# Decoder layer on one core: the maxima of self attention sent by DMA, and the head of the next stage moved into its last slots

## The chip, the cores and the metric

One core of a Trainium2 chip runs one program. Its engines are TensorE (matmuls; "PE" in the profile, its weight loads "PEld"), VectorE (DVE), ScalarE (ACT), GpSimd (POOL) and SyncE (SP), which here only issues DMAs. The metric is the device time of one execution in microseconds.

## What is computed

One post-norm decoder layer on x of shape (4, 512, 128). Three sublayers, each followed by a sum and a layer norm without affine part:

```python
# 16 heads of 64, batches of 512 rows
q, k, v = x Wq + bq, x Wk + bk, x Wv + bv
attn = softmax(causal(q k^T / 8)); x = layernorm(x + concat(attn v) @ Wo + bo)
# 16 heads of 8, 77 context rows per batch
q, k, v = x Wq^T, ctx Wk^T, ctx Wv^T
x = layernorm(x + concat(softmax(q k^T / sqrt(8)) v) @ Wo^T)
# one 128x128 product with x and the kernel rounded to fp8 (e4m3)
x = layernorm(x + (fp8(bf16(x) / s_in) @ fp8(kernel / s_k)) * s_in * s_k + bias)
```

## The kernel before, in words

The program has two stages with a barrier between them: `self_attention` and `rest_of_layer`. They share the eight banks of PSUM (`banks`, 512 columns each) and `attn_t`, which holds the transposed attention output of all pairs of heads.

**Self attention** goes over 32 units (UNITS): v = batch × 8 + pair of heads. TensorE, ScalarE, VectorE and GpSimd each have a function `slot(u)`, called for u from −2 to 32, and in slot u work for four units is interleaved: the scores of unit u, the maxima and values of unit u + 1, the q and k projections of unit u + 2, and the sums and the weighing of unit u − 1. The order of calls within `slot` is each engine's order of work. Engines meet by semaphores that count units (or units times 3 for groups). Products that need precision are three products of high and low halves (`q_hi`, `q_lo`, ...).

The softmax needs each row's maximum before the scores are exponentiated. TensorE computes q k^T a first time with q stationary (`maxima`, L108, banks 2 and 3, in three FILLS), VectorE reduces each fill to one column (`maxima`, L312, into `neg_max`), and the column has to become a row, because the scores are kept transposed (keys on partitions). Before, TensorE transposes `neg_max` against an identity at the slot's end (`rows`, L138, 8 matmuls into banks 2 and 3), and ScalarE copies the result to `shift` (L261) at the beginning of the next slot. `scores` (L124) then computes three products per tile and adds the row by a product of `ones_r` with `shift` (L129). The scores of a unit go through banks 0 and 1 in three GROUPS: key tile 0 (512 columns), tile 1 (384), tiles 2 and 3 (256 + 128). After each group ScalarE takes the exponential (L255), and GpSimd masks the diagonal blocks (L370) and adds the tiles (L388, L395, L397) for the row sums. A slot later TensorE makes the sums (L149, L151) and the weighing (L158, banks 6 and 7), ScalarE takes the logarithm and the exponential of it (L283, L287), and VectorE refines the reciprocal and writes `attn_t` (L338, L342, L346). VectorE also makes the low halves of q and k (L321). SP issues all loads at the start (L408 to L417), the constants of the second stage (`later`) last.

**The second stage** has a written-out order per engine of small pieces: `y(b)` output projection (L575, 64 matmul instructions), `add`, `stats`, `power`, `scale` of the layer norms, `t` and `x` and `u` and `o` and `r` transposes (L546), `q(b)` (L587), `m(b, k)` the scores for maxima (L596, read by VectorE at L867, eight per batch), `s(b, k)` the scores (L615, four per batch), `p` the weighing (L626), `z` and `f` (L548). `USES` lists the order in which pieces use each of five bank places; `claim`, `wait_filled` and `wait_taken` follow from it. Ahead of the pieces TensorE does `bias()` (b_v times Wo, L555), `y(0)`, and `context()` (the context's keys L562 and values L566). VectorE adds b_o, rounds the FFN weights to fp8 (`rounding`, L801 to L805, and L908), and makes `kx_lo` (L912); ScalarE makes `kx_hi` (L740); GpSimd adds the bias to x (L778), which SP loads at the stage's start (L525). TensorE waits for `fk_out`, `sel_out` and `vx_out` behind `context()`.

## Time and profile before

| | |
|---|---|
| Median of 2 runs | 461.64 us (460.3 and 462.98) |
| Profiled execution | 464.28 us |
| Its span, first to last instruction | 461.8 us |
| Mean granted TensorE clock | 0.95 of full speed |

Times in the rows are microseconds from the span's start, unless marked ns. In a timeline a row is: start, duration (of merged ones: from the first's start to the last's end), engine, line, operation, output and inputs, shapes, and how many; in brackets, how long the engine had been idle and what ended that. "x2" of the matmuls is the pair of heads, which run side by side on the two halves of the array. Matmuls are pipelined, so a duration is longer than the distance to the next start; the distance is the pace.

### The profile page before, as it was taken

The page shows a single profiled execution, that of the slowest core. Times are in us where ns is not written, and L with a number is a line of the kernel's source. Part 1 is how long each engine was busy: PE and PEld are TensorE (multiplying, and loading weights), DVE is VectorE, ACT ScalarE, POOL GpSimd, SP SyncE. Part 2 cuts the span into 40 slices and gives each one's busy share as a digit, 9 for nine tenths or more (in the row PEclk, how much of TensorE's full clock was granted, in tenths as well). Part 3 has the DMA queues.
Part 4 walks back from the last instruction along what each step waited for, and adds up shares of the span by engine and source line. Part 5 has one row for each costly group of instructions (what it writes and reads, how often), then busy time and mean ns, then how long its engine had stood idle before and what let it go on. Part 6 is the DMA issues. An engine that isn't in the chain of part 4 may idle for free. (4 is left out here: it accounts for less than half of the span.)

```text
span 461.8 us, 10048 instructions
## 1 busy us (share of the span) xinstructions
PE 406.6 (88%) x3954; PEld 290.6 (63%) x3954; DVE 306.7 (66%) x907; ACT 253.9 (55%) x370; POOL 236.8 (51%) x302
## 2 busy tenths in 40 slices
PE   3789999999999999999999999987798977898831
PEld 1577677777776776777677767654796734453320
DVE  1557877777777778777777777733254483376697
ACT  2257666766776677667656766642101136688631
POOL 2367865665566556655655665563516120033564
PEclk9889999999999999999999999999989888999955
DMA  7300000000000000000000000000200000000001
GB/s 249 110 2 1 1 2 2 2 1 1 1 2 1 1 1 3 2 1 1 1 1 3 1 1 1 1 1 6 87 1 1 1 0 1 1 1 0 2 23 68
DMA packets 4558, 6.87 MB, mean 15 GB/s; under 512 B 1440, under 2 KB 2976, under 8 KB 4384
## 3 DMA queue, kind: packets, MB, share of 16 engines
q1 hardware_dynamic: 4512, 6.24, 4.0%
q8 instruction: 31, 0.51, 0.5%
q14 instruction: 15, 0.12, 0.1%
HBM read 5.19 MB, written 1.05 MB: 14 GB/s over the span
## 5 line engine op out<-in xcount | busy, mean ns | idle before, releaser
L312 DVE CUSTOM_DVE_ANT_0 unused<-banks,neg_mask 128x512 bf16<-128x512 f32 (+3 forms) x256 | 112.6, 486 | 44.1 <-PE banks L108 44.0
L255 ACT ACTIVATE probs<-banks 128x768 f32<-128x768 f32 (+1 forms) x96 | 84.8, 884 | 58.2 <-PE banks L129 58.2
L370 POOL TENSOR_SCALAR_AFFINE_SELECT probs<-probs 128x256 f32<-128x256 f32 x128 | 50.8, 409 | 110.8 <-ACT probs L255 108.1
L158 PE MATMUL banks<-probs,v_nat 128*64 128x256 f32 (+3 forms) x512 | 74.4, 432 | 0.0
L158 PEld LDWEIGHTS banks<-probs,v_nat 128*64 128x64 f32 x512 | 37.1, 137 | 46.0 <-issue 40.8
L388 POOL TENSOR_TENSOR p_sum<-probs 128x768 f32<-128x768 f32 x32 | 58.6, 1831 | 2.7
L762 POOL TENSOR_TENSOR rstd<-var_e,halves 128x4 f32<-128x4 f32 x12 | 12.7, 1056 | 81.6 <-DVE var_e L843 81.6
L124 PE MATMUL banks<-q_hi,k_hi 64*128 64x512 f32 (+3 forms) x256 | 46.2, 357 | 2.9 <-ACT probs L255 2.9
L129 PE MATMUL banks<-shift,ones_r 64*128 64x512 f32 (+3 forms) x256 | 45.4, 351 | 0.0
L321 DVE SCALAR_TENSOR_TENSOR q_lo<-banks,bias_qk,q_hi 128x512 fp32r<-128x512 f32 x32 | 24.0, 750 | 29.2 <-ACT q_hi L277 29.2
L395 POOL TENSOR_TENSOR p_sum<-p_sum,probs 128x512 f32<-128x512 f32 x32 | 40.9, 1279 | 2.7
L124 PE MATMUL banks<-q_lo,k_hi 64*128 64x512 f32 (+3 forms) x256 | 42.0, 324 | 0.0
L124 PE MATMUL banks<-q_hi,k_lo 64*128 64x512 f32 (+3 forms) x256 | 41.8, 322 | 0.0
L261 ACT CAST shift<-banks 128x512 fp32r<-128x512 f32 x32 | 18.8, 587 | 40.3 <-PE banks L138 40.3
L108 PE MATMUL banks<-k_hi,q_hi 64*128 64x512 f32 (+3 forms) x256 | 37.2, 326 | 1.6 <-DMA attn_t<-w_qkv 1.6
L703 ACT ACTIVATE p_t<-banks 77x1024 f32<-77x1024 f32 x32 | 30.9, 1015 | 13.9 <-PE banks L615 13.9
L867 DVE TENSOR_REDUCE top<-banks 128x8 f32<-128x616 f32 x32 | 24.4, 793 | 18.9 <-PE banks L596 18.9
L575 PE MATMUL banks<-wo_s,attn_t 128*128 128x128 f32 x256 | 32.6, 294 | 3.0 <-POOL vx L787 2.5
L575 PEld LDWEIGHTS banks<-wo_s,attn_t 128*128 128x128 f32 x256 | 32.1, 210 | 3.5 <-issue 2.7
L200 PE MATMUL banks<-x_hi,w_hi 64*128 64x512 f32 x128 | 27.0, 416 | 7.3 <-DMA ident_r<-ident_f 6.4
L338 DVE TENSOR_TENSOR banks<-banks,r_near 128x512 f32<-128x512 f32 x32 | 22.4, 699 | 16.0 <-ACT r_near L287 12.0
L129 PEld LDWEIGHTS banks<-shift,ones_r 64*128 64x128 f32 x256 | 24.7, 189 | 11.5 <-ACT shift L261 11.4
(121 smaller groups left out, 849.5 us busy)
## 6 DMA issues: line engine op xcount, KB each, us to landing
attn_t<-w_qkv SPq DMA_DIRECT2D x1, 1344.0 KB, 8.2
attn_t<-xT SPq DMA_DIRECT2D x4, 256.0 KB, 8.5
x_s<-x_nat SPq DMA_DIRECT2D x1, 1024.0 KB, 6.1
out<-y_out SPq DMA_DIRECT2D x4, 256.0 KB, 2.0
wo_s<-wo SPq DMA_DIRECT2D x1, 512.0 KB, 7.8
neg_mask<-causal SPq DMA_DIRECT2D x1, 256.0 KB, 3.1
w_x_s<-w_x SPq DMA_DIRECT2D x1, 256.0 KB, 7.0
attn_t<-w_qkv SPq DMA_DIRECT2D x1, 192.0 KB, 2.3
```

Of the source, the lines that this page charges most:

```text
L108: last = mm(mx[:, h, at:at + n], q_hi[HALF[h], v % 3, i * T:(i + 1) * T], k_hi[HALF[h], v % 3, 0:n], start=True, stop=True)
L124: mm(st[:, h, at:at + n], k[HALF[h], par, ks], q[HALF[h], par, j * T:S], start=(c == 0), stop=False)
L129: last = mm(st[:, h, at:at + n], ones_r[HALF[h], :], shift[HALF[h], v % 2, j * T:S], start=False, stop=True)
L158: last = mm(o_ps[HALF[h], j * T:S], v_nat[:, v // 2 % 2, j, v % 2, HALF[h]], p_of(v, j, h, 0, S - j * T), start=(j == 0), stop=(j == NT - 1))
L200: last = mm(aux[qk], w[HALF[h], qk, p, :], x[HALF[h], xs], start=(part == 0 and c == 0), stop=(part == 1 and c == 2))
L255: nc.scalar.activation(probs[:, v % 2, AT[j]:AT[j] + 2 * n].rearrange("p (h s) -> p h s", h=2), st[:, :, 0:n], ACT.Exp, scale=D ** -0.5).t ...
L312: last = V.tensor_tensor_reduce(out=unused[:, h, at:at + n], in0=mx[:, h, at:at + n], in1=neg_mask[:, S - n:S], scale=-1.0, scalar=3.0e38, ...
L370: return nc.gpsimd.affine_select(out=blk, in_=blk, compare_op=ALU.is_ge, fill=0.0, base=0, pattern=pattern + [[1, T]], channel_multiplier=-1)
L388: nc.gpsimd.tensor_tensor(acc[:, :, :], heads(0, T, S), heads(1, 0, S - T), ALU.add).then_inc(added, 1)
L395: nc.gpsimd.tensor_tensor(acc[:, :, T:], acc[:, :, T:], heads(2, 0, 2 * T), ALU.add).then_inc(added, 1)
L575: last = mm(dst[:, i * T:(i + 1) * T], attn_t[:, p, at:at + T], wo_s[:, p, :], start=(p == 0), stop=(p == PAIRS - 1))
L703: nc.scalar.activation(p_t[:, k, 2 * half:2 * half + 2, :], place[bank][0:C, :, :], ACT.Exp, scale=DK ** -0.5).then_inc(taken[bank], 1)
```

## The change

**Maxima.** `rows`, its identity `ident_r` and ScalarE's copy are gone. `neg_max` holds one column per unit, head and tile, and SP sends each column of 128 numbers by one DMA into one row of `shift` (rows 0 and 64; the others are zeroed once): 2, 2 and 4 DMAs behind the three fills, 256 in all. Each fill and parity of unit has its own semaphore. TensorE waits for the first two fills ahead of the first group's `ones` product and for the third ahead of the second group's; VectorE waits for the DMAs of two units earlier before it overwrites `neg_max`. `maxima` no longer waits for `shift`.

**Groups** go in the reverse order: tiles 2 and 3, then 1, then 0. GpSimd's selects and additions follow: four selects as before, and four additions (512, 256, 256, 512 columns over both heads) for three (768, 512, 256).

**Loads.** The twelve constants are issued one after each unit's rows from unit 1, x_nat after unit 13.

**Moved pieces.** FFN weights: VectorE in slot 27, ahead of the last three operations of the slot. Bias product and context keys: TensorE in slot 30, with VectorE's addition there and ScalarE's `kx_hi` at the end of slot 30 ahead of its logarithm; `kx_lo` in VectorE's slot 31. y(0) and y(1): in quarters of eight products in slots 31 and 32, into banks 4 and 5. x plus bias: batch 0 at the head of GpSimd's slot 31, the others behind its last slot. `halves` is set in the first stage.

**Second stage.** It starts with y(0) and y(1) marked filled, then the context's values. The single-bank places are banks 4 and 5 and a new USES list goes with it. The wait for `vx_out` is in the first `p`. Orders on all engines were written anew; TensorE's begins:

```python
# before, after bias(), y(0), context()
y(1); y(2); t(0); t(1); q(0); m(0, 0); m(0, 1); m(0, 2); m(0, 3); m(0, 4); y(3); q(1); t(2); m(0, 5)
# after, after context() (values only)
y(2); t(0); y(3); q(0); t(1); m(0, 0); m(0, 1); m(0, 2); m(0, 3); q(1); m(0, 4); m(0, 5); t(2); m(0, 6)
```

The pieces ahead of the first s(0, 0) are otherwise the same; VectorE has sixteen m ahead of it in both.

The core of the diff:

```diff
-        GROUPS = (((0, 0),), ((1, 0),), ((2, 0), (3, 256)))
+
+        GROUPS = (((2, 0), (3, 256)), ((1, 0),), ((0, 0),))
...
+        def rows_of(v, k):
+
+            return 32 * len(FILLS[k]) * (v // 2 + 1)
...
                 if k == 0:
                     pe.wait_ge(qh_out, v + 1)
                     pe.wait_ge(kh_out, v + 1)
-                    if v:
-                        pe.wait_ge(rows_out, v)
                 if v or k:
                     pe.wait_ge(max_out, 3 * v + k)
                 for i, at in FILLS[k]:
@@ -123,24 +148,16 @@
...
-                    if g == 0:
-                        pe.wait_ge(rows_out, v + 1)
+                    if (j, at) == GROUPS[g][0] and g < 2:
+                        for f in ((0, 1), (2,))[g]:
+                            pe.wait_ge(rows_in[f][v % 2], rows_of(v, f))
                     for h in (0, 1):
                         last = mm(st[:, h, at:at + n], ones_r[HALF[h], :], shift[HALF[h], v % 2, j * T:S],
                                   start=False, stop=True)
                 last.then_inc(st_done, 1)
 
-            def rows(v):
-
-                pe.wait_ge(max_out, 3 * v + 3)
-                for i in range(NT):
-                    for h in (0, 1):
-                        last = nc.tensor.transpose(mx[:, h, i * D:(i + 1) * D], neg_max[HALF[h], v % 2, i, :],
-                                                   ident_r[HALF[h], HALF[h]])
-                last.then_inc(rows_done, 1)
-
             def sums(v):
-                pe.wait_ge(summed, v + 1)
+                pe.wait_ge(added, 4 * v + 4)
...
+            def bias():
+
+                pe.wait_ge(later_in, LOADS)
+                pe.wait_ge(ql_out, UNITS)
+                for p in range(PAIRS):
+                    last = mm(aux[0][:, 0:E], bv_s[:, p:p + 1].broadcast_to([128, 128]), wo_s[:, p, :],
+                              start=(p == 0), stop=(p == PAIRS - 1))
+                last.then_inc(bias_done, 1)
+
+            def context_keys():
+                pe.wait_ge(kl_out, UNITS)
+                mm(aux[1][:, 0:B * C], wx_s[:, 1, :], ctx_s[:, :, :].rearrange("p b k -> p (b k)"),
+                   start=True, stop=True).then_inc(keys_done, 1)
+
+            def project_out(b, i):
+
+                if i == 0:
+                    pe.wait_ge((bias_out, keys_out)[b], 1)
+                    pe.wait_ge(o_out, (b + 1) * PAIRS)
+                at = b * S + i * T
+                for p in range(PAIRS):
+                    last = mm(aux[b][:, i * T:(i + 1) * T], attn_t[:, p, at:at + T], wo_s[:, p, :],
+                              start=(p == 0), stop=(p == PAIRS - 1))
+                last.then_inc(y_done, 1)
+
             def slot(u):
                 if has(u):
                     scores(u, 0)
@@ -211,8 +253,13 @@
                     maxima(u + 1, 0)
                 if has(u + 2):
                     project(u + 2, 0)
+                if u == LAST - 1:
+                    bias()
+                    context_keys()
                 if has(u + 1):
                     values(u + 1, 0)
+                if u == LAST:
+                    project_out(0, 0)
                 if has(u):
                     scores(u, 1)
                 if u == -2:
@@ -223,15 +270,24 @@
                     values(u + 1, 1)
                 if has(u + 2) and u > -2:
                     project(u + 2, 1)
+                if u == LAST:
+                    project_out(0, 1)
                 if has(u):
                     scores(u, 2)
                 if has(u + 1):
                     maxima(u + 1, 2)
+                if u == LAST:
+                    project_out(0, 2)
+                if u == LAST + 1:
+                    project_out(0, 3)
+                    project_out(1, 0)
+                    project_out(1, 1)
                 if has(u - 1):
                     sums(u - 1)
                     weigh(u - 1)
-                if has(u + 1):
-                    rows(u + 1)
+                if u == LAST + 1:
+                    project_out(1, 2)
+                    project_out(1, 3)
 
...
                 if has(u):
-                    act.wait_ge(rows_done, u + 1)
-                    nc.scalar.copy(shift[:, u % 2, :].rearrange("p (i h q) -> p h i q", i=NT, h=2),
-                                   mx[:, :, 0:2 * T].rearrange("p h (i q) -> p h i q", i=NT)).then_inc(rows_out, 1)
                     exponentials(u, 0)
...
+                if u == LAST - 1:
+                    act.wait_ge(keys_done, 1)
+                    for k in range(4):
+                        last = nc.scalar.activation(
+                            kept["kx_hi"][:, :, k, :], aux[1][:, 0:B * C].rearrange("p (b k) -> p b k", b=B),
+                            ACT.Copy, scale=mask_s[:, k:k + 1])
+                    last.then_inc(keys_hi_out, 1)
...
             def maxima(v, k):
-                if k == 0 and v >= 2:
-                    dve.wait_ge(rows_done, v - 1)
+                if v >= 2:
+                    dve.wait_ge(rows_in[k][v % 2], rows_of(v - 2, k))
...
                         last = V.tensor_tensor_reduce(
                             out=unused[:, h, at:at + n], in0=mx[:, h, at:at + n], in1=neg_mask[:, S - n:S], scale=-1.0,
-                            scalar=3.0e38, op0=ALU.add, op1=ALU.min, accum_out=neg_max[:, v % 2, i, h * D:h * D + 1])
+                            scalar=3.0e38, op0=ALU.add, op1=ALU.min, accum_out=neg_max[:, v % 2, h, i:i + 1])
                 last.then_inc(max_out, 1)
...
@@ -328,10 +389,16 @@
                     maxima(u + 1, 1)
                 if has(u + 2):
                     low_half(u + 2, 0)
+                if u == LAST - 1:
+                    total_bias()
                 if has(u + 1):
                     maxima(u + 1, 2)
                 if has(u + 2):
                     low_half(u + 2, 1)
+                if u == LAST - 4:
+                    ffn_weights()
+                if u == LAST:
+                    keys_low()
...
+            def total_bias():
+                dve.wait_ge(bias_done, 1)
+                V.tensor_tensor(kept["bias_bc"][:, :], aux[0][:, 0:E], bo_s[:, :], ALU.add).then_inc(bias_out, 1)
+
+            def keys_low():
+                dve.wait_ge(keys_hi_out, 1)
+                for k in range(4):
+                    last = V.scalar_tensor_tensor(
+                        out=kept["kx_lo"][:, :, k, :], in0=aux[1][:, 0:B * C].rearrange("p (b k) -> p b k", b=B),
+                        scalar=mask_s[:, k:k + 1], in1=kept["kx_hi"][:, :, k, :].bitcast(f32), op0=ALU.mult, op1=ALU.subtract)
+                last.then_inc(keys_out, 1)
...
+            def ffn_weights():
+
+                dve.wait_ge(later_in, LOADS)
...
+                V.tensor_copy(kept["neg_sel"][:, :, :], sel_s[:, :].unsqueeze(2).broadcast_to([128, 4, C])).then_inc(prep, 1)
+                dve.wait_ge(prep, 3)
+                V.tensor_scalar(fk_v[:, :], fk_s[:, :], kept["sc_r"][:, 1:2], None, ALU.mult).then_inc(prep, 1)
+                dve.wait_ge(prep, 4)
+                for n, step in enumerate(rounding(V, fk_v[:, :], fk_m[:, :], i32, ALU)):
+                    step().then_inc(prep, 1)
+                    dve.wait_ge(prep, 5 + n)
+                V.tensor_tensor(kept["fkq"][:, :], fk_v[:, :], fk_m[:, :], ALU.add).then_inc(prep, 1)
...
-                for j in (0, 1):
-                    pool.wait_ge(exp_out, 3 * u + j + 1)
-                    causal(heads(j, 0, T), [[0, 2]]).then_inc(masked, 1)
-                pool.wait_ge(masked, 3 * u + 2)
+                if u == LAST:
+                    add_bias(0)
+                pool.wait_ge(exp_out, 3 * u + 1)
+                causal(heads(2, 0, T), [[0, 2]])
+                causal(heads(3, 0, T), [[0, 2]]).then_inc(masked, 1)
+                pool.wait_ge(exp_out, 3 * u + 2)
+                causal(heads(1, 0, T), [[0, 2]]).then_inc(masked, 1)
+                pool.wait_ge(masked, 3 * u + 1)
                 if u >= 2:
                     pool.wait_ge(sum_done, u - 1)
-                nc.gpsimd.tensor_tensor(acc[:, :, :], heads(0, T, S), heads(1, 0, S - T), ALU.add).then_inc(added, 1)
+                nc.gpsimd.tensor_tensor(acc[:, :, T:], heads(1, T, 3 * T), heads(2, 0, 2 * T), ALU.add).then_inc(added, 1)
+                pool.wait_ge(added, 4 * u + 1)
+                nc.gpsimd.tensor_tensor(acc[:, :, 2 * T:], acc[:, :, 2 * T:], heads(3, 0, T), ALU.add).then_inc(added, 1)
                 pool.wait_ge(exp_out, 3 * u + 3)
-                for j in (2, 3):
-                    last = causal(heads(j, 0, T), [[0, 2]])
-                last.then_inc(masked, 1)
-                pool.wait_ge(masked, 3 * u + 3)
-                pool.wait_ge(added, 2 * u + 1)
-                nc.gpsimd.tensor_tensor(acc[:, :, T:], acc[:, :, T:], heads(2, 0, 2 * T), ALU.add).then_inc(added, 1)
-                pool.wait_ge(added, 2 * u + 2)
-                nc.gpsimd.tensor_tensor(acc[:, :, 2 * T:], acc[:, :, 2 * T:], heads(3, 0, T), ALU.add).then_inc(summed, 1)
+                causal(heads(0, 0, T), [[0, 2]]).then_inc(masked, 1)
+                pool.wait_ge(masked, 3 * u + 2)
+                nc.gpsimd.tensor_tensor(acc[:, :, 0:T], heads(0, T, 2 * T), heads(1, 0, T), ALU.add).then_inc(added, 1)
+                pool.wait_ge(added, 4 * u + 2)
+                nc.gpsimd.tensor_tensor(acc[:, :, T:], acc[:, :, T:], heads(0, 2 * T, S), ALU.add).then_inc(added, 1)
+
+            def add_bias(b):
...
+            def rows(v):
+
+                if v >= 2:
+                    sp.wait_ge(st_done, 3 * (v - 1))
+                for k, fill in enumerate(FILLS):
+                    sp.wait_ge(max_out, 3 * v + k + 1)
+                    for i, _ in fill:
+                        for h in (0, 1):
+                            sp.dma_start(shift[h * D:h * D + 1, v % 2, i * T:(i + 1) * T].bitcast(f32),
+                                         neg_max[:, v % 2, h, i:i + 1].bitcast(f32)).then_inc(rows_in[k][v % 2], 16)
+
+            sp.wait_ge(filled, 1)
+            for v in range(UNITS):
+                rows(v)
+                for dst, src in later[v - 1:v] if v else ():
+                    sp.dma_start(dst, src).then_inc(later_in, 16)
+                if v == len(later) + 1:
+                    sp.dma_start(kept["x_s"][:, :, :, :], x_nat).then_inc(x_nat_in, 16)
...
+            for b in range(EARLY):
+                pe.sem_inc(filled[BANK[f"y{b}"][0]], 1)
             context()
-            pe.wait_ge(fk_out, 1)
-            pe.wait_ge(sel_out, 1)
-            pe.wait_ge(vx_out, 2)
...
```

## Rows read from the trace of the kernel before

**Rows 1.** Busy time by stretch: start:end, length, engines, PEclk, DMA share, GB/s
```profile
100.00:140.00 40.00, 40.00 (x416) 28.59 (x414) 31.59 (x97) 27.03 (x41) 24.84 (x33) 1.00 0.01 1
```

**Rows 2.** Timeline of one slot, 191 to 201 us
```profile
191.65 0.44 PE L149 MATMUL banks<-probs,ones 128*64 128x128 f32 x4
...
193.20 0.08 DVE L312 DVE_READ_ACCUMULATOR2_ANT neg_max<- 128x1 f32 x1
...
194.82 0.47 PE L138 MATMUL banks<-ident_r,neg_max 64*128 64x64 f32 x8
...
195.09 0.48 PE L124 MATMUL banks<-q_hi,k_hi 64*128 64x512 f32 x2
...
195.41 0.40 PE L124 MATMUL banks<-q_lo,k_hi 64*128 64x512 f32 x2
...
195.53 0.69 DVE L346 SCALAR_TENSOR_TENSOR attn_t<-banks,r_neg 128x512 f32<-128x512 f32 x1
195.64 0.40 PE L124 MATMUL banks<-q_hi,k_lo 64*128 64x512 f32 x2
...
196.30 0.40 PE L108 MATMUL banks<-k_hi,q_hi 64*128 64x512 f32 x2
...
196.85 0.69 DVE L312 CUSTOM_DVE_ANT_0 unused<-banks,neg_mask 128x512 bf16<-128x512 f32 x1
...
198.08 0.08 DVE L312 DVE_READ_ACCUMULATOR2_ANT neg_max<- 128x1 f32 x1
...
198.40 0.34 PE L108 MATMUL banks<-k_hi,q_hi 64*128 64x384 f32 x2
...
199.63 0.29 PE L124 MATMUL banks<-q_hi,k_hi 64*128 64x256 f32 x2
...
200.50 0.39 PE L108 MATMUL banks<-k_hi,q_hi 64*128 64x256 f32 x4
...
200.82 0.44 PE L149 MATMUL banks<-probs,ones 128*64 128x128 f32 x4
```

**Rows 3.** Timeline of SP's DMA issues
```profile
8.62 0.50 SPq L417 DMA_DIRECT2D row_mask_s<-row_mask  x1
9.16 0.52 SPq L417 DMA_DIRECT2D row_sel_s<-row_sel  x1
```

**Rows 4.** DMA issues: queue, count, size, us from issue to landing
```profile
out<-y_out SPq DMA_DIRECT2D x4, 256.0 KB, 2.0
...
row_mask_s<-row_mask SPq DMA_DIRECT2D x1, 2.0 KB, 6.6
row_sel_s<-row_sel SPq DMA_DIRECT2D x1, 2.0 KB, 6.3
```

**Rows 5.** The page's costliest groups: GpSimd's addition of 512 columns
```profile
L395 POOL TENSOR_TENSOR p_sum<-p_sum,probs 128x512 f32<-128x512 f32 x32 | 40.9, 1279 | 2.7
```

**Rows 6.** Timeline around the barrier and in the second stage
```profile
304.75 0.46 PE L138 MATMUL banks<-ident_r,neg_max 64*128 64x64 f32 x8
...
321.63 2.02 PE L555 MATMUL banks<-wo_s,b_v_s 128*128 128x128 f32 x16 [1.65 <-PEq L23]
...
356.95 9.04 PE L575 MATMUL banks<-wo_s,attn_t 128*128 128x128 f32 x64
...
366.03 0.69 DVE L825 TENSOR_TENSOR r_s<-banks,x_s 128x512 f32<-128x512 f32 x1 [6.75 <-PE banks L575]
...
368.15 2.20 DVE L867 TENSOR_REDUCE top<-banks 128x8 f32<-128x616 f32 x3
...
377.75 0.46 PE L615 MATMUL banks<-q_hi,kx_hi 32*77 32x512 f32 x4 [0.18 <-DVE top L867]
```

**Rows 7.** The chain that ended last: y(0)
```profile
324.16 7.41 PE banks L575 x64
```

**Rows 8.** Timeline of VectorE's FFN weights: the first and the last of ten
```profile
324.19 0.17 DVE L901 RECIPROCAL sc_r<-scales_s 128x2 f32<-128x2 f32 x1
...
326.42 0.32 DVE L909 CAST neg_sel<-row_sel_s 128x308 fp32r<-128x308 f32 x1
```

190 lines of the change are left out of this document (76 added, 114 removed), and 10 rows, old and new, of the table USES.

## The prediction, written before the changed kernel was run

> **What bounds the kernel now.** I read the busy table by stretches first. In the 40 us from 100 to 140 us TensorE is busy for all 40 us at full clock, VectorE for 31.6, ScalarE for 27.0, GpSimd for 24.8 and the DMA engines for almost nothing [rows 1]. So self attention, which is two thirds of the span, goes at TensorE's pace, but VectorE is at 79% and could become the bound soon. The second view is the timeline of one slot [rows 2]. From one start of the sums to the next it is 200.82 − 191.65 = 9.17 us. TensorE's marks in it are: sums at 191.65, transposes of the maxima at 194.82, first score group at 195.09, the three fills of maxima at 196.30, 198.40 and 200.50. The third view is the start and end of the second stage [rows 6, 7]: it begins at 321.63, the first s(0,0) starts at 377.75, and 461.8 is the end of the span. In those 56 us TensorE works through y(0) to y(3) almost alone.
>
> **The slot: what goes.** Between the transposes and the first score group lie 0.27 us, which disappear with the transposes. The first group (four pairs of 512 columns) lasts from 195.09 to 196.30, 1.21 us. Four clean pairs of this size take 0.23 us each (195.41 to 195.64), 0.93 in all. The other 0.28 us are a start after an unfinished operand and the wait for ScalarE's copy of the maxima into `shift`. Now the small group (tiles 2 and 3) goes first; it took from 199.63 to 200.50, 0.87 us [rows 2]. The large group goes last at 0.93. So a slot loses 0.27 + 0.28 = 0.55 us and takes perhaps 0.05 back in scatter: 0.50 us, giving 8.67. ScalarE also loses a 0.59 us copy per slot, worth nothing since it isn't the bound. Thirty slots have all these parts (units 0 to 29): **−15.0 us**.
>
> Does anything else come due first? VectorE's loop: the last of the three operations after r_near ends at 195.53 + 0.69 = 196.22, and the first maxima then start at 196.85 and end at 198.16 [rows 2]. In the new slot TensorE has the first fill ready 0.27 + (1.21 − 0.87) = 0.6 us earlier, so VectorE starts it at about 196.25, just as it becomes free, and ends at 197.6. TensorE asks for that bank at 198.40 − 0.6 = 197.8. It holds by 0.2 us, so VectorE is next in line but not yet late. The large exponential now ends the slot; its successor on TensorE is 4 us off, while before it stood right in front of the second group. GpSimd's additions become four (512, 256, 256, 512 columns) for three (768, 512, 256), at 1.28 us for 512 [rows 5]; after the last exponential it needs one select and two additions, about 2.5 us, and the sums ask for them some 7 us later. No cost.
>
> **The maxima by DMA.** Eight transfers per unit, each of 128 elements of 4 bytes from 128 partitions into one row. Queued behind them on SP are the next fills' rows, and one constant per unit in units 1 to 12 (x_nat after 13). Two questions: does the queue keep up, and does the last one land in time? SP issued row_mask and row_sel, 128 rows of 16 bytes each, 0.54 us apart [rows 3], and they landed at 8.62 + 6.6 and 9.16 + 6.3, 0.24 us apart [rows 3, 4]. Eight in a slot are then between 1.9 us and 4.3 us of an 8.67 us slot. No row shows a read of 4 bytes or 128 writes into one partition. From above, if the elements went through one engine instead of sixteen, one transfer would be 16 × 0.24 = 3.8 us; from below 0.24. I take 0.47, the issue spacing, since the nearest rows have the same number of pieces.
> Landing: the last fill ends at 193.28, 1.63 us after the sums begin [rows 2], about 1.5 in the new slot. Four transfers follow, the last issued at 1.5 + 0.1 + 3 × 0.47 = 3.0. The output transfers landed 2.0 us after issue [rows 4], so it lands at 5.0. It is wanted by the `ones` product of the second group: 3.17 (sums and weighing, 191.65 to 194.82) + 0.87 + 1.9 (from the first fill at 196.30 to 0.2 before the second at 198.40) = 5.94. It is hidden as long as a landing takes up to 2.9 us. If that cover is gone, each further 0.1 us costs 31 × 0.1 = 3.1 us.
> A rule speaks against this. The Trainium skill, "DMA: Bandwidth & Descriptors", section "Rules for kernel authors", says that a strided last dimension becomes one descriptor per element, and its section "Bandwidth" gives a floor of about 10.5 ns per packet for the other kind of DMA queue. An estimate from that page would be 128 × 10.5 ns = 1.34 us a transfer, 10.8 us a slot, and a kernel at about 500 us; this case's 0.24 us between two landings of 128 pieces disagrees with it, for pieces of 16 bytes.
>
> **FFN weights in slot 27.** In the old place they span 324.19 to 326.74 on VectorE, 2.55 us [rows 8], beside TensorE's y(0), so they cost nothing. In slot 27 they stand ahead of the three operations that free banks 6 and 7 (values of unit 29 wait for `o_out`) and of the next maxima. VectorE has 0.2 us to spare in that loop, so TensorE waits: **+2.3 us**. The other way, if the idle time of VectorE elsewhere in the slot takes half of it, it is 1.2.
>
> **Slots 30 to 32.** From the transposes at 194.82 to the last ones at 304.75 there are twelve slots of 9.16 us, so slot 30, without projections, was no shorter: it waited for exponentials [rows 2, 6]. New: 8.67, less the two project parts (six pairs of 0.23, 1.4), plus bias 2.02 [rows 6] and keys 0.54: 9.85, **+0.7**. ScalarE's four kx_hi and VectorE's kx_lo lie beside it. From 304.75 to 321.63 it was 16.9 us. New, TensorE's work alone: scores 0.87 + 0.7 + 0.93 = 2.5; sums and weighing 2 × 3.17 = 6.3; two y at 7.41 [rows 7] = 14.8; 0.5 for the ending: 24.1, **+7.2**. The waits for exponentials vanish under the projections.
> The second stage thus starts at 321.6 − 15.0 + 2.3 + 0.7 + 7.2 = 316.8.
>
> **Second stage.** Before, 377.75 − 321.63 = 56.1 us to s(0,0). After: value matmuls 1.0 (eight, half of the bias's sixteen, [rows 6]), y(2) 7.4, a transposition 0.6, y(3) between 7.4 and the 9.0 of its run at a lower clock [rows 6, 7], say 8.2, and 0.4 of gaps: 17.6. Then VectorE is the bound. It needs 2.1 for sum and statistics of batch 3 (366.03 to 368.15), and 16 maxima must be done before s(0,0), at 2.20/3 = 0.73 us [rows 6], 11.7. Before, five of them lay in the shadow ahead of y(3); now none does. Two q_lo are 1.4 and bank waits 0.8 (what was left over between 366.03 and 377.6): 16.0. So s(0,0) starts 33.7 us into the stage, **−22.4**. The bias product, k, the FFN weights, y(0), y(1), the wait for x_nat and for vx are all gone from this path; late next are VectorE's maxima. From s(0,0) on, 84.1 us as before; reordered banks and pieces there I cost at zero, with ±3.
>
> **Sum.** 316.8 + 33.7 + 84.1 = 434.6 us of span, 27.2 below 461.8. That execution took 464.28 against a median of 461.64 (460.3 and 462.98), so I set the change off against the median: 461.64 − 27.2 = **434.4 us**.
>
> **Rivals.**
> (A) As forecast, 434.4, own range 427 to 442: 0.68.
> (B) The landing of the rows takes the place of the removed copy. Were it 3.5 us instead of 2.0, TensorE would wait 0.6 us at the second group of each slot, 31 × 0.6 = 18.6: 453. For: the 2.0 is that of stores in large pieces, and no row shows a landing of 4-byte pieces; against: the 0.9 us of cover. 0.10.
> (C) The DMA queue is the bound, which ends slower. The place is SP's queue of eight element-wise transfers; from 8.67/8 = 1.08 us per transfer it sets the slot, and from 1.19 us (27.2 us spread over 31 slots is 0.88) the whole kernel is slower than before. At 1.3 us a slot is 10.4: 434.4 + 31 × 1.73 = 488. For: nothing in the trace shows 4-byte pieces into one partition. Against: 0.24 us for the nearest kind. 0.09. (The skill's price above would make it this rival, from that page's figure.)
> (D) VectorE becomes the bound and gives part of the gain back: its maxima start 0.2 us late in each slot (6 us), and before s(0,0) it needs 4 us more: 444. For: 79% busy and 0.2 us of slack; against: the sum above just holds. 0.13.
>
> **Numbers.** A measurement of this kernel tells about 2% from no change, so faster means below 452.4. A, D and a third of B are faster: 0.83. The rest of B and the mild edge of C are within 2%: 0.08. Slower: 0.09. The range takes A whole and D, and B up to the point where the gain of the slots is lost: 425 to 455.
>
> **What would show it.** The starts of the sums 8.6 to 8.8 us apart in 100 to 260 us; no wait of the `ones` product (L129's place) for a DMA; landings of the rows under 2.9 us; VectorE's maxima of fill 0 with almost no idle time ahead; a single longer slot (about 11 us) near unit 27; the second stage starting near 317, its first s(0,0) 34 us later, and 84 us from there. The forecast is wrong if landings pass 2.9 us, if slots stay at 9.1, or if s(0,0) comes later than 38 us into the stage.

## The result: the time, and the profile after

The changed kernel takes 451.65 us (median of 11 runs, 449.05 to 453.28), the kernel before 464.95 us (10 runs, the two known ahead among them). The ratio of the runs is 0.9721, 95% interval 0.968 to 0.9762: 2.8% faster, 13 us. The forecast was faster by 27.2 us. The sign was right and 451.65 lies in the stated range; over half of the gain did not come. The profiled execution took 452.47 us with a span of 450.4, where 434.6 had been worked out. So 15.8 us of span have to be found. Some runs of the last two experiments fell in a slower state of the chip and are left out of their ratios.

First the busy table of 100 to 140 us, the stretch of [rows 1], after the change:

```profile
100.00:140.00 40.00, 39.01 (x394) 28.19 (x392) 31.68 (x92) 23.88 (x36) 24.18 (x36) 1.00 0.09 4
```

TensorE was busy for all of the 40 us before; now it is idle for one of them, at the same full clock, and the DMA share went from 0.01 to 0.09. TensorE still sets the pace, yet something new makes it wait. The summary of waits (engine, line, what for: us in all, times, longest) between 20 and 300 us names it:

```profile
ACT probs L312 <- PE banks L155: 111.8, 63, 4.1
...
PEld banks L155 <- DMA shift<-neg_max: 9.5, 11, 1.5
PE banks L155 <- DMA shift<-neg_max: 6.0, 10, 1.2
...
PE banks L194 <- DVE attn_t L413: 2.6, 1, 2.6
```

ScalarE's and GpSimd's large waits cost nothing, since they don't set the pace. The two rows on TensorE do: L155 is the `ones` product (L129 before), and ten times it stood for a DMA of the maxima, 6.0 us together; L194, the values, stood once for 2.6.

One slot in which this happens, 187 to 197 us, as [rows 2] are of before:

```profile
187.22 0.44 PE L166 MATMUL banks<-probs,ones 128*64 128x128 f32 x4
...
188.73 0.08 DVE L373 DVE_READ_ACCUMULATOR2_ANT neg_max<- 128x1 fp32r x1
...
190.38 0.39 PE L149 MATMUL banks<-q_hi,k_hi 64*128 64x256 f32 x2
...
192.31 0.68 DVE L373 CUSTOM_DVE_ANT_0 unused<-banks,neg_mask 128x512 bf16<-128x512 f32 x1
...
193.05 0.34 PE L149 MATMUL banks<-q_hi,k_lo 64*128 64x384 f32 x2
...
193.78 0.45 PE L155 MATMUL banks<-shift,ones_r 64*128 64x384 f32 x2 [0.39 <-DMA shift<-neg_max]
...
196.48 0.33 PE L166 MATMUL banks<-probs,ones 128*64 128x128 f32 x2
```

Sums start at 187.22, and the first score group follows at once at 190.38: transposes and copy are gone. VectorE's last column of the third fill is out at 188.73 + 0.08. The second group's last product before the `ones` product starts at 193.05, and `ones` would follow 0.17 later, at 193.22; it starts at 193.78. The slot lasts 196.48 − 187.22 = 9.26 us, of which 0.56 are this wait. Here are the four DMAs of that fill on SP, each view with the landing behind it where the view of the tile gives one:

```profile
188.84 0.47 SPq L532 DMA_DIRECT2D shift<-neg_max  x1
...
188.84 1.11 SPq L532 DMA_DIRECT2D shift<-neg_max  x2
...
189.36 1.25 SPq L532 DMA_DIRECT2D shift<-neg_max  x2
...
190.00 1.24 SPq L532 DMA_DIRECT2D shift<-neg_max  x2
DMA to landing us min/median/max: 2.1/2.6/3.1
```

The issues start at 188.84, 189.36, 190.00 and about 190.65: 0.52 apart for the first pair and 0.64 for the others. The one of 190.00 landed after 2.1 us, the one of 190.65 after 3.1, at about 193.75, and TensorE went on at 193.78. While it was under way, one packet of another queue passed (DMA view of 190.66 to 193.8 us; queue, kind: packets, MB, share):

```profile
q1 hardware_dynamic: 394, 0.00, 6.9%
q8 instruction: 1, 0.02, 1.9%
```

That is a packet of 16 KB of the engines' own code. Of the 191 DMAs of rows issued from 60 to 270 us, 172 landed after 1.9 to 2.4 us; the other 19 took 2.6 to 4.3 us, and in all 19 an instruction packet was in flight. There were 27 such packets in those 210 us, and 40 of the 172 that landed in time had one in flight too, so not each of them makes a landing late. Ahead of 60 us two rows landed late without one (issued at 31.50 and 32.01, 3.1 us each), beside the 512 KB of `wo_s`, which were on their way from 30.81 to 34.78 us.

Four other stretches were longer than forecast. The slot with the FFN weights (VectorE's op at L435, then TensorE's wait and the pace of pairs of 512 columns behind it):

```profile
269.39 1.42 POOL L493 TENSOR_TENSOR p_sum<-p_sum,probs 128x512 f32<-128x512 f32 x1
269.72 1.18 DVE L435 TENSOR_SCALAR fk_v<-ffn_k_s,sc_r 128x128 f32<-128x128 bf16 x1
...
272.75 0.68 DVE L405 TENSOR_TENSOR banks<-banks,r_near 128x512 f32<-128x512 f32 x1
...
274.93 0.39 PE L194 MATMUL banks<-w_hi,x_hi 64*128 64x256 f32 x2 [2.60 <-DVE attn_t L413]
...
277.54 0.63 PE L217 MATMUL banks<-x_lo,w_hi 64*128 64x512 f32 x2
...
277.97 0.63 PE L217 MATMUL banks<-x_hi,w_lo 64*128 64x512 f32 x2
...
280.23 0.44 PE L166 MATMUL banks<-probs,ones 128*64 128x128 f32 x4
```

It goes from 267.04 to 280.23, 13.19 us, where 10.97 were forecast. The row of windows for 276 to 280 us has TensorE's clock (third number from the end) under full speed:

```profile
276.00:280.00 4.00, 4.00 (x28) 3.25 (x26) 1.75 (x7) 2.67 (x4) 2.38 (x3) 0.57 0.08 1
```

And the last slots and the second stage, to be held against [rows 6, 7]:

```profile
300.10 0.44 PE L166 MATMUL banks<-probs,ones 128*64 128x128 f32 x4
...
304.33 2.05 PE L245 MATMUL banks<-wo_s,attn_t 128*128 128x128 f32 x16
...
329.04 1.07 PE L666 MATMUL banks<-w_x_s,ctx_t_s 128*77 128x128 f32 x8 [1.01 <-PEq L42]
...
338.53 7.41 PE L675 MATMUL banks<-wo_s,attn_t 128*128 128x128 f32 x64 [0.35 <-DVE r_s L894]
...
345.98 0.69 DVE L894 TENSOR_TENSOR r_s<-banks,x_s 128x512 f32<-128x512 f32 x1 [5.98 <-PE banks L675]
...
348.11 0.79 DVE L936 TENSOR_REDUCE top<-banks 128x8 f32<-128x616 f32 x1
...
356.30 0.80 DVE L936 TENSOR_REDUCE top<-banks 128x8 f32<-128x616 f32 x1 [0.93 <-PE banks L696]
...
361.50 2.21 DVE L936 TENSOR_REDUCE top<-banks 128x8 f32<-128x616 f32 x3 [0.98 <-PE banks L696]
...
363.63 0.72 PE L715 MATMUL banks<-q_hi,kx_hi 32*77 32x512 f32 x4
```

The second stage begins at 329.04 (forecast 316.8), and s(0,0) stands at 363.63, 34.6 us into it (forecast 33.7, before 56.1). From there it is 86.8 us to the end (before 84.1). TensorE's clock ahead of s(0,0), by the row of windows:

```profile
352.00:364.00 12.00, 11.04 (x40) 5.22 (x42) 9.96 (x15) 2.35 (x4) 0.55 (x1) 0.50 0.00 0
```

### The profile page after: what moved, and what is told of

Same layout as the page of the kernel before. It is cut to its first block and busy times, and to the rows that moved or that the text cites. A ratio compares the mean times of both kernels' runs of the same rounds, so it can differ in the third digit from the quotient of the medians.

```text
span 450.4 us, 9848 instructions
## 1 busy us (share of the span) xinstructions
PE 395.6 (88%) x3698; PEld 279.9 (62%) x3698; DVE 307.3 (68%) x907; ACT 233.8 (52%) x338; POOL 237.8 (53%) x334
## 2 busy tenths in 40 slices
DMA packets 41277, 6.93 MB, mean 15 GB/s; under 512 B 38288, under 2 KB 39696, under 8 KB 41104
## 5 line engine op out<-in xcount | busy, mean ns | idle before, releaser
L155 PE MATMUL banks<-shift,ones_r 64*128 64x256 f32 (+3 forms) x256 | 42.7, 328 | 7.5 <-DMA shift<-neg_max 7.5
L149 PE MATMUL banks<-q_hi,k_hi 64*128 64x256 f32 (+3 forms) x256 | 43.7, 336 | 1.6 <-ACT probs L312 1.6
L149 PE MATMUL banks<-q_lo,k_hi 64*128 64x256 f32 (+3 forms) x256 | 41.9, 322 | 0.0
L149 PE MATMUL banks<-q_hi,k_lo 64*128 64x256 f32 (+3 forms) x256 | 41.6, 320 | 0.0
L485 POOL TENSOR_TENSOR p_sum<-probs 128x512 f32<-128x512 f32 x32 | 41.3, 1290 | 0.0
L405 DVE TENSOR_TENSOR banks<-banks,r_near 128x512 f32<-128x512 f32 x32 | 22.4, 699 | 20.2 <-ACT r_near L348 17.9
L155 PEld LDWEIGHTS banks<-shift,ones_r 64*128 64x128 f32 x256 | 24.6, 187 | 12.6 <-DMA shift<-neg_max 9.5
L149 PEld LDWEIGHTS banks<-q_hi,k_hi 64*128 64x128 f32 x256 | 24.6, 187 | 10.1 <-issue 5.1
L133 PEld LDWEIGHTS banks<-k_hi,q_hi 64*128 64x128 f32 x256 | 24.7, 188 | 8.0 <-issue 2.2
L217 PE MATMUL banks<-x_lo,w_hi 64*128 64x512 f32 x128 | 26.6, 409 | 0.0
```

What stands on the lines that cost most here:

```text
L133: last = mm(mx[:, h, at:at + n], q_hi[HALF[h], v % 3, i * T:(i + 1) * T], k_hi[HALF[h], v % 3, 0:n], start=True, stop=True)
L149: mm(st[:, h, at:at + n], k[HALF[h], par, ks], q[HALF[h], par, j * T:S], start=(c == 0), stop=False)
L155: last = mm(st[:, h, at:at + n], ones_r[HALF[h], :], shift[HALF[h], v % 2, j * T:S], start=False, stop=True)
L217: last = mm(aux[qk], w[HALF[h], qk, p, :], x[HALF[h], xs], start=(part == 0 and c == 0), stop=(part == 1 and c == 2))
L485: nc.gpsimd.tensor_tensor(acc[:, :, T:], heads(1, T, 3 * T), heads(2, 0, 2 * T), ALU.add).then_inc(added, 1)
```

## The experiments

The ratios are each against runs of the kernel before on the same chip; its median was 466.06 us for the first four, 465.8 for the next four and 463.87 for the last two.

**Are the late landings the cause?** If they are, TensorE should stop losing time once each group waits for its own tile alone: tile 0's rows, sent last, are then wanted only by the third group. Kernel e1_split changes the semaphores and nothing else; this is TensorE's side of it:

```diff
-                    if (j, at) == GROUPS[g][0] and g < 2:
-                        for f in ((0, 1), (2,))[g]:
-                            pe.wait_ge(rows_in[f][v % 2], rows_of(v, f))
+                    if (j, at) == GROUPS[g][0]:
+                        for i in ((3, 2), (1,), (0,))[g]:
+                            pe.wait_ge(rows_in[i][v % 2], rows_of(v))
```

> One semaphore pair per key tile instead of one per fill, so that the second group waits for tile 1's two rows only and the last group for tile 0's. Theory (late landings): in the changed kernel a slot is 8.65 us when every row lands in time and 9.1 to 9.7 when the fourth DMA of the last fill lands after 3.0 us or more instead of 2.0; from the sums of unit 0 to those of unit 26 that costs about 6 us, and 0.7 in unit 28. Here tile 1's rows are issued 1.3 us earlier and tile 0's are wanted 2 us later, so all slots from 60 to 260 us should be 8.6 to 8.7 and the kernel 6 to 7 us faster than the changed one (about 445 where that has 451.65). Rival (VectorE's loop or ScalarE sets the long slots, and the DMA named there merely came last): slots of 9.1 and more stay, time within 2 us of the changed kernel.

Measured: 444.55 us (442.52 to 445.04), ratio 0.9533 (0.9471 to 0.9594), span 439.9. Apart from two of 8.97 and 8.96 and one of 9.53, all slots up to the FFN weights last 8.62 to 8.66, and the landings are as late as before (least, median and largest 1.9, 2.0 and 4.3). The waits of the `ones` product that are left (same view and stretch) both stand ahead of 42 us, in the first units:

```profile
PE banks L155 <- DMA shift<-neg_max: 2.4, 2, 1.8
```

So the lateness is the same and, behind the first units, its price is gone: the waits of the second group were a loss of 6.0 us between the first sums and those at the head of the FFN slot (232.1 us in the changed kernel, 226.1 here). The first sums themselves stand 2.2 us earlier here (32.74 against 34.96); in e7_all and e9_best, which have the same semaphores, they stand at 34.06 and 32.55, so what that part is worth is not settled.

The three slots that stay long (sums at 41.37, 111.36 and 180.80) have another cause: TensorE waits there for VectorE's maxima, of which the first shows in the view:

```profile
48.37 0.44 PE L133 MATMUL banks<-k_hi,q_hi 64*128 64x384 f32 x2 [0.66 <-DVE neg_max L374]
```

These are the slots in which VectorE has one more operation than in the others, `x_lo` (1.24, 0.68 and 0.68 us at 45.86, 115.86 and 185.29), right ahead of the first maxima. The kernel before has it too and no longer slot for it. Together the three cost 1.5 us, and the changed kernel has them at the same units: the slot of 187.22 shown above is one, and here it takes 8.96, so of its 0.56 us of waiting only 0.30 was the landing's price.

**FFN weights.** e2_ffn_late moves VectorE's `ffn_weights()` behind its last work of self attention:

```diff
-                if u == LAST - 4:
+                if u == LAST + 1:
                     ffn_weights()
```

> The FFN weights' ten VectorE operations move from slot 27 to slot 32, where VectorE waits 6.6 us for the last unit's sums. Theory: in slot 27 they cost more than their own 2.55 us, since TensorE stands still for 2.6 us behind attn_t, then 0.7 for the maxima, and its clock falls to the lower level from 276 to 280 us; slot 27 should go from 13.2 to 8.7 us and the kernel lose 4.5 us (about 447). Rival (only the length of the chain counts, 2.3 us as forecast): 449.5. Rival (they delay slot 32 as much): no change.

Measured: 447.14 us (446.47 to 448.22), ratio 0.9599 (0.9539 to 0.9658), span 445.4. The slot is 8.65 us long instead of 13.19, which is 4.5, and the waits for DMAs are as they were (6.5 us in 9).

**How much do the DMAs bring?** e3_transposes puts the transposes and ScalarE's copy back and keeps the new group order and all the moved pieces (for want of memory `neg_max` has one buffer, and VectorE never waits for it between 60 and 260 us):

```diff
-                    if (j, at) == GROUPS[g][0] and g < 2:
-                        for f in ((0, 1), (2,))[g]:
-                            pe.wait_ge(rows_in[f][v % 2], rows_of(v, f))
+                    if (j, at) == GROUPS[g][0] and g == 0:
+                        pe.wait_ge(rows_out, v + 1)
...
+            def rows(v):
+                pe.wait_ge(max_out, 3 * v + 3)
+                for i in range(NT):
+                    for h in (0, 1):
+                        last = nc.tensor.transpose(mx[:, h, i * D:(i + 1) * D], neg_max[HALF[h], 0, i, :],
+                                                   ident_r[HALF[h], HALF[h]])
+                last.then_inc(rows_done, 1)
...
+                    act.wait_ge(rows_done, u + 1)
+                    nc.scalar.copy(shift[:, u % 2, :].rearrange("p (i h q) -> p h i q", i=NT, h=2),
+                                   mx[:, :, 0:2 * T].rearrange("p h (i q) -> p h i q", i=NT)).then_inc(rows_out, 1)
```

> The DMA part undone alone: the maxima go through TensorE's eight transposes and ScalarE's copy again (single neg_max, the FFN scratch inside another tile, for want of memory), with the new order of groups and all moved pieces kept. Theory (a slot's gain of 0.5 us comes from transposes and the wait for the copy): slots of 8.65 + 0.27 for the transposes + up to 0.3 for the copy, 8.9 to 9.2 without late landings, so the part is worth 0.25 to 0.55 us in 31 slots less 6.7 lost: the kernel 1 to 10 us slower than the changed one, 453 to 462. In the new order the copy must be there 0.4 us after the transposes, so I expect the upper half, 457. Rival (the gain was the order of the groups): slots of 8.7 to 8.9 and a time at or below 451.

Measured: 467.5 us (466.71 to 468.3), ratio 1.004 (1.0008 to 1.0073), span 465.5: ten us above what I expected. Its slots up to the FFN weights last 9.39 to 9.44 (one 9.52), longer than the 9.17 of before [rows 2], and the wait for the copy stands in nearly all of them (20 to 330 us):

```profile
PEld banks L157 <- ACT shift L331: 14.1, 30, 0.5
PE banks L157 <- ACT shift L331: 8.0, 29, 0.3
```

The products ahead of the first `ones` product are now of 256 columns and not of 512, so they hide less of the copy. So the reverse order pays only together with the DMAs: without them the moved pieces and the new order together are even with before.

**What is a landing worth without cover?** e4_wait_all waits for all three fills ahead of the first `ones` product:

```diff
-                    if (j, at) == GROUPS[g][0] and g < 2:
-                        for f in ((0, 1), (2,))[g]:
+                    if (j, at) == GROUPS[g][0] and g < 1:
+                        for f in (0, 1, 2):
```

> All eight rows are waited for ahead of the first group's ones product, as the old order of groups would need. Theory (landing 2.0 us after issue, the fourth issued 3.4 us after the sums begin): the last row lands 5.45 us after the start of the sums and is wanted at 3.6, so each slot waits 1.8 us, 10.4 to 10.5 in all, and the kernel is about 31 x 1.8 less the 6.7 of stalls it replaces = 50 us slower: near 500. Rival (TensorE catches up, since VectorE and ScalarE wait less afterwards): under 470.

Measured: 523.95 us (523.46 to 524.29), ratio 1.1244 (1.1176 to 1.1312), span 521.4; slots of 10.64 to 10.73 us, and every fourth or fifth of 12.21 to 12.24. Between 20 and 300 us:

```profile
PE banks L155 <- DMA shift<-neg_max: 50.9, 25, 5.9
```

So the wait for the last row, once nothing covers it, costs 2.05 us in a common slot (10.70 less 8.65); 1.8 of it stands in the trace as the wait. In the six slots of 12.2 the wait is no longer than in the others. What is longer is TensorE's own work, because its clock is at the lower level for a part of each of them. In the one from 77.17 to 89.40 (a row of windows, then two products of 384 columns, 0.32 us apart instead of 0.18):

```profile
84.00:88.00 4.00, 4.00 (x34) 3.96 (x32) 2.29 (x8) 1.67 (x3) 1.31 (x4) 0.57 0.06 4
...
85.31 0.60 PE L149 MATMUL banks<-q_lo,k_hi 64*128 64x384 f32 x2
85.63 0.60 PE L149 MATMUL banks<-q_hi,k_lo 64*128 64x384 f32 x2
```

The clock thus makes 1.5 us in each of the six, 9 in all. The kernel lies some 24 us above what I expected: by these, by 0.25 us in each common slot, and by its start, as the first sums stand at 45.02 us instead of 34.96. Why the clock falls in every fourth or fifth slot, while each has the same wait, stays open.

**Control and y.** c0_after is the changed kernel unedited, to stand beside the next three.

> The changed kernel itself, on the same chip as the three beside it: 0.972 of the kernel before, slots of 8.65 us with some ten of 9.1 to 9.8 between them, 34.6 us from the second stage's start to s(0,0), about 87 from there. If the long slots move to other units from one execution to the next, they hang on when code is fetched and not on the unit.

Measured: 451.27 us (450.17 to 452.69), ratio 0.9667 (0.9597 to 0.9737), span 450.3. Up to the FFN weights the long slots are at the same units as in the first trace, with somewhat other lengths; the slot behind the FFN weights takes 8.66 us instead of 9.33. s(0,0) starts at 363.45.

e5_late_y takes y(0) and y(1) out of the last slots and does them at the head of the second stage:

```diff
-                if u == LAST:
-                    project_out(0, 0)
...
             for b in range(EARLY):
-                pe.sem_inc(filled[BANK[f"y{b}"][0]], 1)
+                y(b)
```

> The sixty-four products each of y(0) and y(1) go back to the head of the second stage, ahead of the context's values; the rest is as changed. Theory: in slots 31 and 32 they cost 8.9 us more than before had there, and in the second stage two y were 14.8, so the move is worth about 6 us and this kernel is 6 us slower than the changed one, 457 to 458. Rival (they only fill time that TensorE would have waited for exponentials in either place, and VectorE's maxima set the second stage): within 2 us.

Measured: 455.14 us (452.35 to 456.9), ratio 0.974 (0.9649 to 0.983), span 452.2. Its second stage, with both products ahead of the values:

```profile
317.30 14.53 PE L662 MATMUL banks<-wo_s,attn_t 128*128 128x128 f32 x128 [1.95 <-PEq L42]
331.66 1.04 PE L653 MATMUL banks<-w_x_s,ctx_t_s 128*77 128x128 f32 x8
...
365.73 0.71 PE L702 MATMUL banks<-q_hi,kx_hi 32*77 32x512 f32 x4
```

The stage begins 11.5 us earlier than in c0_after (328.76) and has 14.4 us more to do; s(0,0) comes 2.3 us later. Having the two products in the last slots is worth 2 to 4 us, less than the 6 that I expected; the time alone (ratios of 0.974 and 0.9667 with overlapping intervals) does not tell it from nothing.

**VectorE ahead of s(0,0).** e6_inter computes y(3) in quarters, with q(0) and the first m between them, so that VectorE has maxima to work on while y(3) goes on:

```diff
-            y(2); t(0); y(3); q(0); t(1); m(0, 0); m(0, 1); m(0, 2); m(0, 3); q(1); m(0, 4); m(0, 5); t(2); m(0, 6)
+            y(2); t(0); y3(0); q(0); y3(1); m(0, 0); m(0, 1); m(0, 2); y3(2); m(0, 3); y3(3); t(1); m(0, 4); q(1); m(0, 5); t(2); m(0, 6)
...
-            add(1, 0); stats(1, 0); add(1, 1); stats(1, 1); scale(1, 0); add(1, 2); stats(1, 2); add(1, 3)
-            stats(1, 3); m(0, 0); q(0); m(0, 1); m(0, 2); m(0, 3); m(0, 4); m(0, 5); m(1, 0); m(0, 6); m(1, 1)
+            add(1, 0); stats(1, 0); add(1, 1); stats(1, 1); scale(1, 0); add(1, 2); stats(1, 2); m(0, 0); q(0); m(0, 1)
+            m(0, 2); m(0, 3); add(1, 3); stats(1, 3); m(0, 4); m(0, 5); m(1, 0); m(0, 6); m(1, 1)
```

> y(3) in quarters, with q(0) and the first four m(0,.) between them, and VectorE's first four maxima and q_lo(0) ahead of add(1,3). Theory (VectorE's sixteen maxima behind y(3) set the time to s(0,0)): about 3.6 us of them and the transposition and projection leave the path, s(0,0) comes 30 to 31 us into the stage instead of 34.6, and the kernel is 4 us faster than the changed one (0.963 of before). Rival (the lower clock and the banks set that stretch): 34 to 35 us, within 1 us.

Measured: 450.26 us (449.3 to 451.85), ratio 0.9647 (0.9578 to 0.9716), span 447.3. In it the four first maxima do go into y(3)'s time:

```profile
327.59 1.07 PE L666 MATMUL banks<-w_x_s,ctx_t_s 128*77 128x128 f32 x8 [0.92 <-PEq L42]
...
342.26 0.80 DVE L946 TENSOR_REDUCE top<-banks 128x8 f32<-128x616 f32 x1 [3.61 <-PE banks L706]
...
346.69 0.69 DVE L904 TENSOR_TENSOR r_s<-banks,x_s 128x512 f32<-128x512 f32 x1 [0.92 <-PE banks L684]
...
360.48 0.71 PE L725 MATMUL banks<-q_hi,kx_hi 32*77 32x512 f32 x4
```

From the sum behind y(3) to s(0,0) it is 13.8 us (346.69 to 360.48), where the changed kernel has 17.65 (345.98 to 363.63): the 3.6 that I expected to leave the path did, though TensorE's clock is at the lower level for the last 3 to 4 us of that stretch here and for 12 there, so not all of it need be the order. But y(3) itself ends later: VectorE takes it up 19.1 us into the stage (346.69 − 327.59) instead of 16.9 (345.98 − 329.04), as q(0) and four m now stand ahead of its end. s(0,0) starts 32.9 us into the stage instead of c0_after's 34.7: 1.8 us, not the 4 expected. Against c0_after's time the gain is 1.0 us, less than these runs can tell from nothing.

**All three.** e7_all is e1_split, e2_ffn_late and e6_inter together.

> Three edits together: a semaphore pair per tile, FFN weights in slot 32, y(3) in quarters. If the parts add, 0.953 of before for the first, 0.012 for the second (less here, 3.0 us instead of 4.5, as slot 27 without a late landing in it was 11.6 us), 0.009 for the third: 0.937 to 0.940, about 436. If the second stage's start is bound otherwise, 0.945.

Measured: **438.06 us** (437.74 to 438.68), ratio 0.9384 (0.932 to 0.9449), span 436.5: 13.2 us below c0_after on the same chip. Its second stage starts at 316.78, where the forecast for the changed kernel had 316.8, and s(0,0) at

```profile
349.82 0.71 PE L726 MATMUL banks<-q_hi,kx_hi 32*77 32x512 f32 x4
```

which leaves 86.7 us to the end, about as in the changed kernel (86.8), and not the 84.1 of before.

**The tail.** Those 2.7 us can be placed by the starts of the same pieces counted from s(0,0). TensorE's s(0,1) is 1.7 us late (5.24 against 3.56), the last FFN product 1.0 (76.33 against 75.31), and behind it the end takes 10.44 us against 8.74. Near that end VectorE's list has a changed order. e8_tail puts it back in the changed kernel:

```diff
-            fp8(2); add(2, 3); stats(2, 3); add(3, 1); scale(2, 3); add(3, 2); fp8(3); stats(3, 1); stats(3, 2)
+            fp8(2); add(2, 3); stats(2, 3); add(3, 1); scale(2, 3); stats(3, 1); fp8(3); add(3, 2); stats(3, 2)
```

> The changed kernel with one thing put back: VectorE's last statistics in the order of before (stats(3,1); fp8(3); add(3,2) instead of add(3,2); fp8(3); stats(3,1)). Theory: of the 2.7 us that the part from s(0,0) to the end grew (84.1 to 86.8), 1.7 are the tail behind the last FFN product (8.7 us before, 10.4 after), because the third layer's batch 1 gets its rstd only at 440.05 and GpSimd's four y_out pieces (3.67 us) then stand ahead of the last two rstd. Expected: rstd of that batch some 5 us earlier, the last two rstd each right behind its var_e, the tail 8.7 to 9.2, the time 1.2 to 1.7 us below the changed kernel, some 450.1 beside 451.5. Rival: the tail grew because TensorE's and ScalarE's last pieces come in another order (u(3) ahead of x(1)), so putting VectorE's order back changes nothing or costs a little, since fp8(3) comes 1.3 us later: 451.5 to 452.5.

Measured: 450.38 us (447.87 to 456.89), ratio 0.9757 (0.9694 to 0.9821), span 448.2. The time does not show 1.7 us, and the ratio is no lower than the changed kernel's 0.9721 and 0.9667; the trace has to tell. GpSimd's last pieces, in the changed kernel:

```profile
440.05 1.01 POOL L854 TENSOR_TENSOR rstd<-var_e,halves 128x4 f32<-128x4 f32 x1 [7.59 <-DVE var_e L912]
441.16 3.67 POOL L860 TENSOR_SCALAR y_out<-r_s,mv,rstd 128x128 f32<-128x128 f32 x4
444.80 2.01 POOL L854 TENSOR_TENSOR rstd<-var_e,halves 128x4 f32<-128x4 f32 x2
```

and in e8_tail:

```profile
434.22 1.25 POOL L854 TENSOR_TENSOR rstd<-var_e,halves 128x4 f32<-128x4 f32 x1 [2.63 <-DVE var_e L912]
435.57 4.17 POOL L860 TENSOR_SCALAR y_out<-r_s,mv,rstd 128x128 f32<-128x128 f32 x4
440.69 1.03 POOL L854 TENSOR_TENSOR rstd<-var_e,halves 128x4 f32<-128x4 f32 x1 [0.94 <-DVE var_e L912]
443.55 1.03 POOL L854 TENSOR_TENSOR rstd<-var_e,halves 128x4 f32<-128x4 f32 x1 [1.83 <-DVE var_e L912]
```

With stats(3,1) late, four pieces of y_out stand ahead of the last two rstd. With the old order they are done at 439.74, before the last product ends, and from s(0,0) (363.06) to the end it is 85.1 us instead of 86.8. The rival, another order on TensorE and ScalarE, falls: both kept the changed one.

e9_best adds the same line to e7_all.

> e7_all (own semaphores per key tile, FFN weights behind the last sums, y(3) in quarters) with VectorE's last statistics in the order of before as well. Theory: the two add up, 438.1 less 1.2 to 1.7: 436.6, a ratio of 0.935 against the kernel before. Rival: no change against e7_all, 438.1.

Measured: 437.06 us (436.26 to 440.54), ratio 0.9487 (0.9435 to 0.9539), span 434.4. That is 1.0 us below e7_all, measured later on the same chip, while its ratio is higher (0.9487 against 0.9384), since the kernel before was faster in that set of runs; so the times don't settle the difference of the two. The span of its profiled execution is 2.1 us lower. Both kernels beat the kernel before and the changed one.

## Why the prediction missed half of the gain

Taken along the span, forecast against measured, the 15.8 us are these. Up to the sums at 267.04 (274.15 before) −7.1 instead of 28 × 0.50 = −14.0: 6.9. The FFN weights' slot 13.19 for 10.97: 2.2. The slot behind it 9.33 for 8.67: 0.7. Slot 30 10.54 for 9.85: 0.7. From 300.10 to the second stage 28.94 for 3.17 + 24.1 = 27.27: 1.7. To s(0,0) 0.9, and 2.7 behind it.

The 6.9 of the first stretch are made up of 6.0 for late landings (changed kernel against e1_split, slot by slot), 1.5 for VectorE in three slots, 0.2 at the start, less 0.8 because a common slot lasts 8.64 and not 8.67.

- **The slot's gain: right.** Undisturbed slots last 8.62 to 8.66 us, where 8.67 was worked out from [rows 2]. VectorE held its loop in them, as the 0.2 us of slack had it. It did not where it has `x_lo` to make besides, an operation that the sum did not look at: three slots, 1.5 us. So rival D, which had 0.2 us in every slot, came in three of them.
- **"It is hidden as long as a landing takes up to 2.9 us": this step failed.** The mechanism stands: beyond the cover TensorE waits at the second group. Two terms were off. The cover was 2.6 us, not 2.9: the fourth issue starts 3.43 us behind the sums (190.65 − 187.22) instead of 3.0, since the first starts at 188.84 (1.6 behind the sums, as forecast) and the fourth 1.8 after it and not 1.41: 0.52 and twice 0.64 for three times 0.47. In an undisturbed slot the product is wanted 193.22 − 187.22 = 6.0 us behind the sums, about as forecast (5.94). And the landing was taken as one number, 2.0 from [rows 4], which was right for the middle and wrong for the edge: 19 of 191 took 2.6 to 4.3 us. A wait sees the latest of the landings, so a tenth of the DMAs made about a third of the slots wait. That cost 6.0 us up to 267.04 and the 0.7 behind the FFN slot. e1_split's span is 10.5 us shorter: these two, 1.6 in the FFN slot and the 2.2 ahead of the first sums. That is rival B in part: it had 0.6 us in every slot from a late middle, and what came was 0.2 us on average from a late edge. That an instruction packet passes in all 19 late cases is shown; that it is the cause was not tested by taking it away.
- **The DMA queue (rival C) did not come.** Four issues take 1.8 us from the first start to the last, so eight are well inside an 8.65 us slot, and q1's packets took 8.7% of the engines' time. The Trainium skill, "DMA: Bandwidth & Descriptors", section "Rules for kernel authors", has one descriptor per element for a strided last dimension, and the trace agrees: 41,277 packets instead of 4,558, some 143 more for each of the 256 DMAs. The 1.34 us per transfer, the estimate made from that page's packet figure, was not seen: issues were 0.64 us apart, and the landing took 2.0 us as a rule.
- **FFN weights, 2.3 forecast, 4.5 measured** (13.19 against e2's 8.65). The bare chain was put at 2.55 from [rows 8]; in slot 27 it takes 3.5 (269.24 to 272.75), mostly because the one multiplication at L435 took 1.18 us and 0.28 in the old place. It started beside GpSimd's addition and ended 0.09 us behind it (270.90 and 270.81). TensorE waited 2.60. Another 1.5 came from its clock: for 276 to 280 us the profile has it at 0.57, and pairs of 512 columns are 0.43 us apart there instead of 0.23, shortly behind the 2.60 us of idleness. In e1_split the same wait of 2.61 was followed by pairs 0.23 apart, and the slot took 11.63.
- **Slots 30 to 32: undersized by 2.4 us.** The first quarter of y(0) takes 1.99 us (304.33 to the next start at 306.32) for the 1.85 that a quarter of 7.41 is, and the barrier 1.0 for 0.5; the rest are small gaps that were not followed one by one, slot 30's 0.7 among them. What y(0) and y(1) bring by their place is 2.3 us at s(0,0), by e5_late_y.
- **s(0,0), 33.7 us into the stage: 34.6 measured, close by two misses that partly cancel.** y(3) was done 16.9 us into the stage for 17.6, and from there it was 17.65 us for 16.0. The first of the sixteen maxima follows add and statistics of batch 3 directly (345.98 to 348.11), as argued, and then VectorE stood twice for TensorE's m, 0.93 and 0.98 us where 0.8 had been put for all bank waits. TensorE's clock was at the lower level (0.50) from 352 to 364 us, a term that the sum had for y(3) alone; how much of the 1.65 it makes is not shown.
- **From s(0,0) on "at zero, with ±3": off by 2.7, inside its own margin.** 1.7 of it is VectorE's one changed order at the tail, shown by e8_tail; the other 1.0 stands already at the last FFN product and is left open.
- e9_best has a span of 434.4 us, about the 434.6 that had been worked out for the changed kernel, but not by the same parts: its FFN weights cost nothing, where 2.3 stood in the sum, and that pays for the 2.4 of slots 30 to 32: the match is luck.
- A small slip in the chances: A, D and a third of B are 0.84 and not 0.83.

## What to carry to other kernels

When a transfer takes the place of work on an engine, ask for its latest landing, not the median, for each wait that gathers several, and give every consumer a semaphore of its own, so that it waits only for what it reads: that change alone has a ratio of 0.953 where the changed kernel has 0.972. Work that leaves one engine's shadow has to be priced with its new neighbours, and a list of pieces whose new order is priced at zero should be followed to the last one, where nothing is left to hide a late small operation.

## What the runs showed of the hardware

- A DMA of 128 elements of 4 bytes, from 128 partitions to one row, lands in 1.9 to 2.4 us as a rule (172 of 191), about as the stores of 256 KB do (2.0) [rows 4]. Back to back the issues are 0.64 us apart, the first two of a fill 0.52; the two at the kernel's head were 0.54 apart [rows 3].
- All 19 landings of 2.6 us and more (up to 4.3) had a packet of instructions in flight with them, as had 40 of the 172 others. Up to the FFN weights the long slots stood at the same units in the traces of the changed kernel, c0_after and e2_ffn_late, the last two from different chips, so they belong to places in the program.
- One VectorE operation of 128x128 (L435) took four times as long (1.18 us for 0.28) when it started beside an addition of GpSimd, and it ended 0.08 to 0.09 us behind that addition, in each of the eight traces that have it in slot 27 (1.18 to 1.19 us). In e2_ffn_late, where GpSimd was done, it took 0.29; there another small one, L432, started beside a GpSimd addition, took 0.71 us for 0.14 and ended with it (313.72 and 313.70). It looks as if these operations stood until GpSimd was through, and were not merely slower. L405 at 189.64, beside GpSimd's addition of 189.56 to 190.85, kept its 0.70 us, so not every operation waits.
- After the same idle time of 2.6 us TensorE's clock fell to the lower level in the changed kernel (0.57 on average over 276 to 280 us) and stayed at the full level in e1_split. In e4_wait_all 1.8 us of idle time stand in each slot, and the clock fell in every fourth or fifth.
